# Flamingo block: one inverse-root instruction per step for both layer norms, and the statistics of x at another place in VectorE's order

## The diff under test

The variances of both layer norms lie side by side in one tile, and so do the roots. In step i POOL makes the root of x for row i-1 and of x1 for row i-5 in one instruction over two columns, between the first and the second multiplication of the probabilities, counted by one semaphore. On VectorE the statistics, aggregate and scale of x for row i stand together in step i, behind the reciprocals for row i-3 and ahead of the residual sum; before, the statistics of row i stood near the end of step i, and aggregate and scale of that row near the start of step i+1. norm_x of row i-1 stays where it was, in step i.

```diff
--- before.py
+++ after.py
@@ -85,7 +85,7 @@
         strict_upper = sb("strict_upper", [P, P], BF16)
         ones_bf = sb("ones_bf", [P, P], BF16)
         tanh_g = sb("tanh_g", [P, 2])
-        minus_half = sb("minus_half", [P, 1])
+        minus_half = sb("minus_half", [P, 2])
         weight = sb("weight", [P, 3, B])
         slot_row = sb("slot_row", [P, TOPK, B], I32)
         slot_token = sb("slot_token", [P, NT], I32)
@@ -122,8 +122,8 @@
         inv_sum = own(H)
         stats1, stats2 = (own(2 * 6).rearrange("p (u n) -> p u n", u=2) for _ in range(2))
         mean1, mean2 = (own(2 * 2).rearrange("p (u n) -> p u n", u=2) for _ in range(2))
-        var1, var2 = own(2), own(2)
-        rstd1, rstd2 = own(2), own(2)
+        variances = own(2 * 2).rearrange("p (u n) -> p u n", u=2)
+        roots = own(2 * 2).rearrange("p (u n) -> p u n", u=2)
         assert used[0] <= E * DC * 2 * I
 
         used[0] = E * DC * 2 * I
@@ -196,8 +196,9 @@
         gates_tanh = sem("gates_tanh")
         bias_scaled = sem("bias_scaled")
 
-        st1, mv1, ve1, rs1, xn1 = (sem(n) for n in ("st1", "mv1", "ve1", "rs1", "xn1"))
-        st2, mv2, ve2, rs2, xn2s = (sem(n) for n in ("st2", "mv2", "ve2", "rs2", "xn2s"))
+        st1, mv1, ve1, xn1 = (sem(n) for n in ("st1", "mv1", "ve1", "xn1"))
+        st2, mv2, ve2, xn2s = (sem(n) for n in ("st2", "mv2", "ve2", "xn2s"))
+        rooted = sem("rooted")
         xb_done = sem("xb_done")
         keys_loaded = [sem(f"keys_loaded{n}") for n in range(2)]
         xT_done, qT_saved = sem("xT_done"), sem("qT_saved")
@@ -325,18 +326,17 @@
             pool.affine_select(out=strict_upper[:, :], in_=ones_bf[:, :], compare_op=ALU.is_gt, fill=0.0, base=0,
                                pattern=[[1, P]], channel_multiplier=-1).then_inc(consts_p, 1)
 
-            def inverse_root(out_, in_, started, used_up, done, b):
-                need(pool, started, b + 1)
-                need(pool, used_up, b - 1)
-                pool.tensor_tensor(out_, in_, minus_half[:, :], ALU.pow).then_inc(done, 1)
-
-            def root_x(b):
-                u = b % 2
-                inverse_root(rstd1[:, u:u + 1], var1[:, u:u + 1], ve1, xn1, rs1, b)
-
-            def root_x1(b):
-                u = b % 2
-                inverse_root(rstd2[:, u:u + 1], var2[:, u:u + 1], ve2, xn2s, rs2, b)
+            def roots_of(i):
+                u = i % 2
+                first, last = (0 if has(i, 1) else 1), (2 if has(i, 5) else 1)
+                if has(i, 1):
+                    need(pool, ve1, i)
+                    need(pool, xn1, i - 2)
+                if has(i, 5):
+                    need(pool, ve2, i - 4)
+                    need(pool, xn2s, i - 6)
+                pool.tensor_tensor(roots[:, u, first:last], variances[:, u, first:last], minus_half[:, first:last],
+                                   ALU.pow).then_inc(rooted, 1)
 
             def norm(b, j):
                 need(pool, inverted[j], b + 1)
@@ -353,12 +353,10 @@
             for i in range(STEPS):
                 if has(i, 3):
                     norm(i - 3, 0)
-                if has(i, 5):
-                    root_x1(i - 5)
+                if has(i, 1) or has(i, 5):
+                    roots_of(i)
                 if has(i, 3):
                     norm(i - 3, 1)
-                if has(i, 1):
-                    root_x(i - 1)
                 if i == 1:
                     tri = tri_e.rearrange("p (a b) -> p a b", a=E)
                     pool.affine_select(out=tri, in_=tri, compare_op=ALU.is_gt, fill=0.0, base=0,
@@ -846,14 +844,14 @@
             def scale_x(b):
                 u = b % 2
                 need(dve, mv1, b + 1)
-                need(dve, rs1, b - 1)
-                nc.vector.tensor_scalar(var1[:, u:u + 1], mean1[:, u, 1:2], EPS, float(HD), ALU.add, ALU.mult).then_inc(ve1, 1)
+                need(dve, rooted, b - 1)
+                nc.vector.tensor_scalar(variances[:, 1 - u, 0:1], mean1[:, u, 1:2], EPS, float(HD), ALU.add, ALU.mult).then_inc(ve1, 1)
 
             def norm_x(b):
                 u = b % 2
-                need(dve, rs1, b + 1)
+                need(dve, rooted, b + 1)
                 need(dve, xT_done, b - 1)
-                nc.vector.tensor_scalar(xn[:, u, :], xs[:, b, :], mean1[:, u, 0:1], rstd1[:, u:u + 1],
+                nc.vector.tensor_scalar(xn[:, u, :], xs[:, b, :], mean1[:, u, 0:1], roots[:, 1 - u, 0:1],
                                         ALU.subtract, ALU.mult).then_inc(xn1, 1)
 
             def max_of(b, j):
@@ -901,15 +899,15 @@
             def scale_x1(b):
                 u = b % 2
                 need(dve, mv2, b + 1)
-                need(dve, rs2, b - 1)
-                nc.vector.tensor_scalar(var2[:, u:u + 1], mean2[:, u, 1:2], EPS, None, ALU.add).then_inc(ve2, 1)
+                need(dve, rooted, b + 3)
+                nc.vector.tensor_scalar(variances[:, 1 - u, 1:2], mean2[:, u, 1:2], EPS, None, ALU.add).then_inc(ve2, 1)
 
             def norm_x1(b):
                 u = b % 2
-                need(dve, rs2, b + 1)
+                need(dve, rooted, b + 5)
                 need(dve, x2T_done, b - 1)
                 need(dve, xn2_stored[u], 16 * (b // 2))
-                nc.vector.tensor_scalar(xn2[:, u, :], xs[:, b, :], mean2[:, u, 0:1], rstd2[:, u:u + 1],
+                nc.vector.tensor_scalar(xn2[:, u, :], xs[:, b, :], mean2[:, u, 0:1], roots[:, 1 - u, 1:2],
                                         ALU.subtract, ALU.mult).then_inc(xn2s, 1)
 
             def low_of_wc(j):
@@ -926,12 +924,13 @@
                     save_logits((i - 7) // QUAD)
                 if has(i, 5):
                     norm_x1(i - 5)
-                if has(i, 1):
-                    mean_x(i - 1)
-                    scale_x(i - 1)
                 if has(i, 3):
                     invert(i - 3, 2)
                     invert(i - 3, 3)
+                if has(i, 0):
+                    stats_x(i)
+                    mean_x(i)
+                    scale_x(i)
                 if has(i, 4):
                     add_attention(i - 4)
                     stats_x1(i - 4)
@@ -961,8 +960,6 @@
                 if has(i, 2):
                     max_of(i - 2, 3)
                     invert(i - 2, 1)
-                if has(i, 0):
-                    stats_x(i)
                 if i == 3:
                     low_of_wc(3)
                 if has(i, 3):
```

## The computation

```python
def _layernorm(x, axis=-1, eps=1e-05):
    m = jnp.mean(x, axis=axis, keepdims=True)
    v = jnp.var(x, axis=axis, keepdims=True)
    return (x - m) / jnp.sqrt(v + eps)

def _L0_xattn_ref(q, k, v, Wc, bc):          # 16 heads of 32 in 4 groups, 128 keys
    ...
    scores = jnp.einsum('bghsd,bgtd->bghst', qh, kh) * scale
    probs = jax.nn.softmax(scores, axis=-1)
    out = jnp.einsum('bghst,bgtd->bghsd', probs, vh)
    out = out.transpose(0, 3, 1, 2, 4).reshape(b, s, D_MODEL)
    return out @ Wc.T + bc

def _L0_ffn_ref(hidden_states, ...):         # 16 experts, the best 2 of each token
    ...
    routing = jax.nn.softmax(router_logits.astype(jnp.float32), axis=-1)
    topw, sel = jax.lax.top_k(routing, TOP_K)
    ...
    hmid = jax.nn.silu(jnp.einsum('th,eih->tei', x, w1)) * jnp.einsum('th,eih->tei', x, w3)
    hmid = hmid * combine[:, :, None]
    moe_out = jnp.einsum('tei,ehi->th', hmid, w2)
    shared = jax.nn.silu(x @ ws_gate.T) * (x @ ws_up.T) @ ws_down.T
    shared = jax.nn.sigmoid(x @ shared_gate_w.T) * shared
    return (moe_out + shared).reshape(b, s, h)

# x is 16 x 128 x 512, ctx_512 is 16 x 128 x 128
x = x + jnp.tanh(g_xattn[0]) * _L0_xattn_ref(_layernorm(x), ctx_512, ctx_512, Wc, bc)
x = x + jnp.tanh(g_ffn[0]) * _L0_ffn_ref(_layernorm(x), ...)
```

## Baseline

| | |
|---|---|
| device time, median of 3 | 465.33 us (463.8 to 466.73) |
| profiled execution, its own time | 466.16 us |
| its span | 464.1 us |
| TensorE busy | 422.6 us, 91% |
| VectorE busy | 303.1 us, 65% |
| ScalarE busy | 225.0 us, 48% |
| POOL busy | 176.4 us, 38% |
| VectorE, 80 to 160 us | 17.5 to 18.0 us busy of each 20 |
| ScalarE, 80 to 160 us | 17.1 to 17.8 us busy of each 20 |
| inverse roots on POOL, one 128x1 each | 32, 0.55 us each |
| idle time of POOL before them | 14.2 us for the scale of x (16 times), 11.5 us for that of x1 (2 times) |
| statistics of x on VectorE (bn_stats, 128x512) | 16, 0.66 us each |

### Profiler output for the unedited kernel

One profiled execution on the slowest core, in us unless ns is written; L12 is line 12 of the kernel. 1 busy time (PEld: TensorE's weight loads), 2 busy tenths in 40 slices (PEclk: granted clock), 3 DMA queues, 4 the chain that ended last, 5 costly groups with the idle time before them and its releaser, 6 DMA issues.

```text
span 464.1 us, 9339 instructions
## 1 busy us (share of the span) xinstructions
PE 422.6 (91%) x2917; PEld 280.8 (61%) x2917; DVE 303.1 (65%) x681; ACT 225.0 (48%) x774; POOL 176.4 (38%) x200
## 2 busy tenths in 40 slices
PE   2688998999989987989699999999999999999997
PEld 2455666666756753434355665556555488888885
DVE  3489989988999745990355555545555887856513
ACT  2869998899799813200144344434443633112211
POOL 3655767576757610002322332233300277730000
PEclk9989999999999999999799999999999999999999
DMA  6413475332221105928415544455442377840202
GB/s 187 142 58 87 151 244 162 94 110 73 69 75 40 48 24 203 448 97 363 157 59 169 184 159 145 154 181 171 146 118 92 115 234 243 284 122 0 90 0 90
DMA packets 27549, 64.84 MB, mean 140 GB/s; under 512 B 5104, under 2 KB 7152, under 8 KB 27248
## 3 DMA queue, kind: packets, MB, share of 16 engines
q1 hardware_dynamic: 21744, 45.40, 27.9%
q0 software_dynamic: 5760, 18.88, 13.5%
HBM read 45.39 MB, written 18.87 MB: 138 GB/s over the span
## 4 chain that ended last, share of the span: by engine, by line
PE 72%; DVE 13%; ACT 8%; issue 4%; DMA 1%; POOL 0%; DVEq 0%; ACTq 0%
PE bank L645 19%; PE bank L607 15%; PE bank L404 9%; PE bank L621 7%; ACT experts L704 6%; PE bank L445 5%; PE bank L462 3%; PE bank L513 3%; PE bank L497 2%; PE bank L450 2%; DVE experts L861 2%; PE bank L504 2%; DVE experts L874 1%; DVE oT_parts L879 1%; PE bank L596 1%
## 5 line engine op out<-in xcount | busy, mean ns | idle before, releaser
L704 ACT ACTIVATE experts<-bank,experts 128x128 f32<-128x128 f32 x256 | 91.7, 415 | 3.2 <-DVE experts L861 3.2
L383 POOL DMA_INDIRECT gathered<-xn_dram,slot_token x40 | 38.6, 964 | 127.5 <-PE bank L404 89.3
L345 POOL TENSOR_TENSOR experts<-experts 128x512 f32<-128x512 f32 x64 | 66.3, 1046 | 39.4 <-DVE experts L868 39.4
L404 PE MATMUL bank<-ident,experts 128*128 128x128 f32 x384 | 60.9, 291 | 19.1 <-DVE experts L856 9.6
L607 PE MATMUL bank<-experts,shared 128*64 x320 | 75.0, 388 | 0.0
L610 PE MATMUL bank<-xnT,shared 128*64 128x256 f32 x320 | 74.9, 388 | 0.0
L404 PEld LDWEIGHTS bank<-ident,experts 128*128 128x128 f32 x384 | 45.5, 147 | 40.4 <-DVE experts L856 12.9
L704 ACT ACTIVATION_READ_ACCUMULATOR experts<-bank,experts 128x1 f32 x256 | 65.5, 256 | 0.0
L645 PE MATMUL bank<-x_parts,ws_parts 128*128 128x512 f32 x264 | 61.7, 391 | 0.0
L607 PEld LDWEIGHTS bank<-experts,shared 128*64 128x64 f32 x320 | 42.9, 139 | 24.7 <-issue 4.7
L645 PEld LDWEIGHTS bank<-x_parts,ws_parts 128*128 128x128 f32 x264 | 49.6, 188 | 10.7 <-issue 0.5
(11 more groups left out here) (138 smaller groups left out, 727.0 us busy)
## 6 DMA issues: line engine op xcount, KB each, us to landing
y_dram<-shared SPq DMA_DIRECT2D x40, 256.0 KB, 2.3
xs<-x SPq DMA_DIRECT2D x16, 256.0 KB, 3.2
experts<-keys_t SPq DMA_DIRECT2D x64, 64.0 KB, 1.9
xn_dram<-experts SPq DMA_DIRECT2D x16, 256.0 KB, 3.3
experts<-w_t SPq DMA_DIRECT2D x1, 4096.0 KB, 14.0
out<-xs SPq DMA_DIRECT2D x16, 256.0 KB, 2.9
ws_down<-wc_t SPq DMA_DIRECT2D x1, 1024.0 KB, 7.4
experts<-ctx SPq DMA_DIRECT2D x4, 256.0 KB, 3.8
```

The lines of the kernel that those rows point to most:

```text
L345: pool.tensor_tensor(p4, p4, s4, ALU.mult).then_inc(normed[j], 1)
L383: pool.indirect_dma_start(gathered[:, t % RING, :], None, xn_dram, bass.IndirectOffsetOnAxis(ap=slot_token[:, t:t + 1].bitcast(U32), axis= ...
L404: last = pe.transpose(dst[:, c * P:(c + 1) * P], src[:, c * P:(c + 1) * P], ident[:, :])
L704: last = nc.scalar.activation(probs[:, h * P:(h + 1) * P], bank[j][:, g * P:(g + 1) * P], ACT.Exp, bias=neg_max[:, h:h + 1], accum_out=row ...
```

## Timing with the edit

The kernel now needs 2.5% more time.

The changed kernel takes 476.76 us (476.61 to 478.05, 4 runs) against 465.85 us for the kernel before: 10.9 us more, ratio 1.0249, 95% interval 1.0225 to 1.0274. Its profiled execution took 476.91 us with a span of 475.1 us.

A forecast was written before the change was run, and what follows sets the result against it. VectorE's order in the attention stage was taken to decide the time: 465.3 + 6.1 (start) + 7.2 (steady steps) = 478.6, with some extra waits 479 us, range 472.5 to 484.5, chance of slower 0.93.

The forecast's parts named there:

- The start: VectorE's first maximum of the scores now waits for the load of x(2): starts about 16.3, 6.1 us later, little caught up.
- The steady step: Statistics, aggregate and scale between VectorE's last reciprocal and the add: about 1.05 us, less 0.4 slack, 0.65 us more per step.
- The step that carried the forecast: VectorE's moved work, until now elsewhere (0.67 us) or covered ahead of the wait, now follows it; slack only 0.4 us.
- The count of steps: Twelve steps have the trio ahead of an add; TensorE hides the first two or three; some ten give +6.5 to +7.5 us.
- The root on POOL: One root of two saved per step; POOL 38% busy, with 0% of the chain that ended last, so counted as nothing.
- the earlier tail: Earlier end of the step's tail on VectorE only makes it wait longer at the reciprocal; no gain counted.
- The strongest way to the other side: TensorE and ScalarE waits absorb both shifts, earlier POOL norms save 0.3 us per step: about 461 us; chance of faster 0.03.
- POOL's earlier products: Within the other side's case: norms on POOL, not held by the second root, come earlier and shorten each step by 0.3 us.

## Afterwards

### Why the prediction was right, and where its sizes were off

**The cause.** The kernel became slower by VectorE's order, not by the merged root: with the order changed alone and two roots kept it took 476.8 us, as with the merged root. The loss has two parts in the attention stage. At the start VectorE's first maximum of the scores waits behind the statistics of x(2), whose load lands at about 16 us: with the statistics, aggregate and scale of x at the end of the step in steps 0 to 2 alone, the kernel took 469.9 us, 6.9 us less. In the steady steps the statistics, aggregate and scale of x (0.99 us) stand between the reciprocal that ScalarE's exponentials release and the residual sum, and so on the loop VectorE, maximum, exponentials, reciprocal; a step went from 9.3 to 9.9 us and twelve steps from 111.8 to 117.9 us.

**The start: 6.1 us forecast, 7.0 us in the two traces, 6.9 us by experiment.** The prediction read it from one wait: the statistics had run at 15.29 behind a maximum at 10.21, so turning the two round makes the maximum wait. That held. The 0.9 us more in the traces is the landing of the load, which moves between executions (the statistics of x(2) ran at 15.33, 16.22, 16.40 and 16.50 us in the four kernels in which they stood ahead of the maximum). That the experiment gives nearly the same number is partly luck, since its interval is 3.4 to 7.7 us. The 256 KB load, issued right behind the 1 MB weight, took 8.9 us to land where the median of such loads is 3.1 us. The page "DMA: Bandwidth & Descriptors" of the Trainium skill, section "Queues, rings and completion order", says that a DMA is split over up to 16 rings, one on each of the same 16 engines, and that each engine takes the descriptors of a ring in order; the long landing fits this, but no run here took the weight away.

**The steady step: 0.65 us forecast, 0.57 us measured, and 6.0 us over the twelve steps where 7.2 us were put in the sum.** The step that carried the forecast was to look not at VectorE's idle time but at where the moved work lands relative to the wait: a microsecond ahead of a wait for ScalarE is covered by it, the same microsecond behind it is on the path, less the 0.4 us by which the exponentials were late anyway. That held: the three took 0.99 us, the exponentials had been late by 0.4 us, and ScalarE now waits about 0.57 us for the maximum in most steps. The count of steps was less exact. Ten steps at 0.65 us are 6.5 us; the 7.2 us of the sum are those of eleven. Of the twelve residual sums with the three ahead of them only that of row 0 waited for TensorE and hid them (1.49 us of waiting), where the prediction had left out two or three; eleven took part, by 0.57 us on average: from sum to sum the shift grew by 1.0, 0.4, 0.6, 0.6, 0.6, 0.3, 0.5, 0.8, 0.6, 0.4 and 0.5 us, and in the last, in which no statistics of x are left ahead of the sum, it fell by 0.2.

**The root on POOL counted as nothing: right.** POOL's two instructions of 0.55 us became one of 0.70 us. POOL went from 176.4 to 173.3 us busy, and nothing on the path noticed: with two roots and the new order the twelve steps took the same 117.9 us. This holds for the place that the change chose. With the three at the end of the step the second norm waits 0.2 us for the single root, and its price there was not separated.

**What the prediction missed: the earlier tail was not simply more waiting.** It said that moving the statistics out of the end of the step would only lengthen the wait at the reciprocal. But the second layer norm, now 0.67 us earlier in VectorE's order, fell onto POOL's product: 1.25 us instead of 0.54. In the changed kernel this stands ahead of a wait for ScalarE of 1.14 us, which covers it, and the first norm escaped a like overlap (0.52 us instead of 0.93), so it hardly shows in the time. It shows as soon as the three instructions are put elsewhere: ahead of the wait the kernel took 475.0 us, at the end of the step 473.5 us, with VectorE busy for 39.3 and 38.6 of 40 us and the first norm at 1.39 and 1.47 us beside POOL's bias sum. With the bias sum made to wait until the norm is done, and nothing else changed, they took 470.6 and 467.5 us. So the path of the changed kernel is the three instructions behind the wait, and right under it lies a second limit, VectorE's own work lengthened by POOL. The strongest way to the other side that the prediction named, waits of TensorE and ScalarE that absorb both shifts, did not happen; POOL's earlier products did not shorten the step either.

**The total: 13.3 us forecast, 10.9 us measured.** In the two traces the shift at the routing is 12.7 us and at the end 11.0 us. No instruction was changed between these two points, and TensorE's granted clock differs there. Same stretch of the routed layers, before and then after (columns: stretch, its length, busy us of PE, PEld, DVE, ACT and POOL, granted clock, DMA share, GB/s):

```profile
208.00:250.00 42.00, 37.72 (x197) 20.18 (x198) 15.27 (x36) 9.58 (x20) 12.05 (x12) 0.92 0.50 184
```

```profile
220.70:262.70 42.00, 37.35 (x213) 20.42 (x214) 15.29 (x37) 9.90 (x22) 12.92 (x13) 1.00 0.55 196
```

Before, the clock of this stretch was granted at 0.92 of full speed, so partly at the lower of its two levels (1.2 and 2.4 GHz), and TensorE started 197 matmuls in 42 us where it started 213 after. This fits the 1.7 us that come back: from the routing to the end the kernel before took 284.3 us, the one with VectorE's order alone changed, whose clock was at 0.96 from 220 to 260 us, 284.1 us, and the changed kernel 282.6 us. Nothing here ties such a stretch to the change, as it falls at different places. Here is the window from 20 to 40 us of the kernel before, of the changed kernel, and of the kernel with VectorE's order alone changed (the clock is the number ahead of the last two):

```profile
20.00:40.00 20.00, 17.02 (x129) 11.88 (x122) 15.97 (x35) 14.13 (x68) 10.25 (x11) 0.91 0.25 69
```

```profile
20.00:40.00 20.00, 14.33 (x100) 10.62 (x104) 12.49 (x31) 15.36 (x67) 13.99 (x13) 0.91 0.15 41
```

```profile
20.00:40.00 20.00, 14.89 (x125) 11.08 (x127) 14.00 (x34) 15.87 (x68) 13.29 (x13) 1.00 0.16 47
```

The first eight projection matmuls, which lie in this window, took 3.57, 3.37 and 2.11 us. So the kernel before and the changed kernel both lost about 1.3 to 1.5 us there, which cancels in the 12.7 us. With the order alone the shift is 10.2 us at the routing (190.0 against 179.8) and 10.0 us at the end (474.1 against 464.1), so 2.5 us less than 12.7 at the routing: 1.5 us are the clock of that window, in which the kernel before lost and this trace did not, and 0.9 us the load, which landed sooner (15.33). Executions with the same mean granted clock can be compared over all rounds: at 0.993 seven of the kernel before took 466.4 us on average and three of the changed kernel 477.1 us, 10.7 us more; at 0.996 it is 464.4 us (three) against 476.9 us (one), 12.5 us more. By these the change costs about 11 to 12.5 us. In the two traces the steady steps were forecast 1.2 us too high and the start 0.9 us too low, which nearly cancels (the residual sum of row 12 moved by 13.0 us), and that part of the agreement is luck. The rest of the way to 10.9 us lies behind the steps and in the clock. Where the clock fell in the executions without a kept trace is not known.

### What to carry to other kernels

In an engine that works in order, a moved instruction is priced by the waits it crosses: put ahead of a wait it is free up to the length of the wait, as long as nothing else grows by it and the engine has idle time left; put behind the wait it lengthens the loop by its own time less the slack (0.57 us for 0.99 us here), and with a load of its own to wait for it holds back all that stands behind it, however ready. Look at the first steps of a pipeline separately, since there the loads are not yet ahead. And before filling a wait on VectorE, look at which POOL instructions the shifted work will now meet; a later start of one POOL instruction was worth 4.4 and 6.0 us in the two kernels here in which VectorE was full.

### What the runs showed of the hardware

VectorE's tensor_scalar from SBUF to SBUF (128x512, f32) takes 0.52 to 0.54 us alone, and 1.18 to 1.47 us if it starts 0.06 to 0.18 us after a POOL tensor_tensor of 1.04 or 1.27 us; in every case in which it took longer than alone, it ended 0.27 to 0.29 us after POOL's instruction did. So the later it starts in POOL's instruction, the less it is held: beside the bias sum it took 1.39 us when it started 0.17 us in, 1.03 us at 0.52 and 0.66 us at 0.90. The statistics, the maxima from PSUM and the copies out of PSUM kept their times (0.66 to 0.69 us) beside POOL too: the statistics at 97.47 in the changed kernel took 0.66 us while POOL multiplied from 97.63 on. The page "SBUF — State Buffer" of the Trainium skill, section "Who interferes with whom", says that VectorE in a two-port mode, which a tensor_scalar can enter, and GpSimd take the shared port pair as an exclusive lock, so that the one that comes second is blocked until the first has finished. The traces agree for the case in which POOL came first, with 0.28 us between POOL's end and VectorE's; the mode itself is not in the trace. The later bias sum, which removed the overlap and brought 1.39 us back to 0.52 us, bears it out.

A root of two columns on POOL took 0.70 us where one column took 0.55 us. Our estimate from these two sizes is that about 0.4 us of it is fixed.
